# One core, an attention layer and two expert banks: the shared expert's first group a turn sooner in attention's last turns

## The chip, the cores and the metric

The kernel runs on one core of a Trainium2 chip as one program in one launch. The metric is device time in microseconds (us) from start to end of the program. The median of three runs of the kernel before is 1517.06 us.

## What is computed

One layer of a language-model tower over 128 sequences of 128 tokens (16384 tokens, width 128): a token table with sine rows for the numbers, a layer norm, attention whose eight heads are mixed before and after the softmax, a second layer norm, and a feed-forward part with a shared expert and two banks of eight experts (capacity 1280 rows each):

```python
h = table[x]
h = h + attention(layernorm(h))                 # heads mixed before and after softmax
x2 = layernorm(h).reshape(16384, 128)
y = gelu(x2 @ Ws1 + bs1) @ Ws2 + bs2            # shared expert
y = y + bank(x2, Wr_sp, W1_sp, W2_sp, ...)      # top-1 of 8 experts, capacity 1280
y = y + bank(x2, Wr_fq, W1_fq, W2_fq, ...)
out = h + y
```

## The kernel before, in words

The program has four blocks, each ended by a barrier of all engines: `setup` (table and folded attention matrices), `attention` (with routing, and the shared expert for the first groups), `experts` (both banks, 80 groups of 256 rows) and `shared_ffn` (the rest of the shared expert, and the gathering of the answers).

Attention takes one sequence of 128 tokens, a *tile*, per turn `k`; there are 128 tiles. Every engine has its own `step(i, k)` and runs it for the turns in order, so the order of instructions on an engine is the order of the code in `step`, turn after turn. A tile goes through a pipeline that is several turns deep. In turn `k`:

- PE (TensorE) makes the scores of tile `k` (L1021), turns the probabilities of tile `k-3` (L1029, into the one PSUM buffer `ps_ut`), multiplies the turned probabilities of tile `k-4` with its values `u` (L1061, into `ps_o`), and makes the values of tile `k-3` (L1072, into `ps_ut` again).
- ACT (ScalarE) copies `ps_ut` out twice a turn, as `u` (L1137) and as turned probabilities `probT` (L1152), and takes the exponentials (L1128).
- DVE (VectorE) masks and maximizes the scores, takes the reciprocal of the sums (L1245), adds the result of tile `k-4` to the residual stream `h_sb` (L1320) and takes its statistics, and does the routing in batches of eight tiles. The counting matrix product of the routing (L1006, L1008, PE, turn 130 for tiles 112 to 119 and turn 138 for 120 to 127) goes into `ps_o`; DVE reads it with L1254 (`counts`), and the next L1061 on PE waits for that read (semaphore `cum_out`).
- POOL (GpSimd) normalizes the exponentials (L932) and sends the routed rows to memory (L740).

The turns 128 to 147 only drain this pipeline. To fill them, eight groups of 256 tokens of the *shared expert* (`HEAD = 8`) are done there. A group `n` passes four kinds of work: DVE normalizes it (L1355), PE turns it (L1088), ACT makes its high part `xT_hi` (L1177) and DVE its low part `xT_lo` (L1376); PE multiplies it up with 12 products (L1097 to L1099, "up"); ACT takes the gelu (L1184, with a table load ahead of the first); PE multiplies it down (L1108, "down"), and DVE adds it to `h_sb` (L1382). Ahead of the first group DVE splits the shared expert's first weights into a high and a low part (L1368, L1371); `ws1_hi` and `ws1_lo` lie in the buffer `w_hi[0]`, `w_lo[0]` of the attention.

Which part is done at the end of which turn is set by three tables of turn to stages: `AFTER` for PE, `BESIDE` for ACT, `BEHIND` for DVE. In stage `n` PE turns group `n`, then multiplies group `n-1` up, then group `n-2` down; ACT makes `xT_hi` of group `n` and the gelu of group `n-1`; DVE normalizes group `n+1`, waits for ACT's `xT_hi` of group `n` and makes its `xT_lo`, and adds group `n-2`. DVE's waiting line is

```python
dve.wait_ge(S["head_xhi"], n + 1)
```

and everything of the next turn on DVE stands behind it. The split of the first routed expert's weights (`split_expert`, L267 and L269) is done by DVE in one of the last turns too; its result is first read by the experts block.

Of the kernel before, what the change touches and what calls it, by code (L numbers as in the profile page):

```python
# [28 lines left out]
TILES = B * N // P  # L29
# [16 lines left out]
HEAD = 8  # L46
# [106 lines left out]
def build(nc, x, weight, num_value, is_num, Wq, Wkv, scale, mix_pre, mix_post, Wout, bout,  # L153
# [11 lines left out]
    with ExitStack() as whole:  # L165
# [18 lines left out]
        with ExitStack() as s:  # L184
            zeros = s.enter_context(nc.sbuf_tensor("zeros", [P, ZERO_ROWS, WIDE], F32))
            s_zeroed = s.enter_context(nc.semaphore("s_zeroed"))
            C = RouterConstants(lambda n, shape, dt=F32: s.enter_context(nc.sbuf_tensor(n, shape, dt)))
            mats = {n: s.enter_context(nc.sbuf_tensor(n, [P, H * D], F32R))
                    for n in ("M_hi", "M_lo", "N_hi", "N_lo")}
            masked = [s.enter_context(nc.sbuf_tensor(f"masked{k}", [P, H * N], F32)) for k in range(2)]  # L190
            off_diag = s.enter_context(nc.sbuf_tensor("off_diag", [P, N], I32))
            setup(nc, x, weight, num_value, is_num, Wq, Wkv, scale, mix_pre, mix_post, Wout,
                  bout, Wr_sp, br_sp, Wr_fq, br_fq, table, kept, sent, ident, ids, mats, masked, off_diag, h_sb, zeros, C, x2)
            attention(nc, banks[0], banks[2], first, C, table, sent, ident, h_sb, ids,
                      gates, norm2, x2, to_row, mats, masked, off_diag, zeros, s_zeroed, answers, s_cleared, turned, rows, s_in)
# [69 lines left out]
def split_expert(nc, dve, slot, s_hi, s_lo, count):  # L265

    nc.vector.tensor_copy(slot.w1_hi[:, :], slot.w1[:, :]).then_inc(s_hi, 1)  # L267
    dve.wait_ge(s_hi, count)
    nc.vector.tensor_tensor(slot.w1_lo[:, :], slot.w1[:, :], slot.w1_hi[:, :].bitcast(F32), ALU.subtract).then_inc(s_lo, 1)  # L269
# [475 lines left out]
def attention(nc, bank, shared, first, C, table, sent, ident, h_sb, ids, gates, norm2,  # L745
# [4 lines left out]
    with ExitStack() as s:  # L750
# [6 lines left out]
        def sem(name):  # L757
            return s.enter_context(nc.semaphore(name))
# [40 lines left out]
        ws1_hi, ws1_lo = w_hi[0][:, 0, 0:FC, :], w_lo[0][:, 0, 0:FC, :]  # L799


        AFTER = {129: (0,), 130: (1,), 131: (2,), 132: (3,), 136: (4,), 138: (5,), 139: range(6, HEAD + 2)}
        BEHIND = {129: (0,), 130: (1,), 131: (2,), 134: (3,), 137: (4,), 139: range(5, HEAD + 2)}
        BESIDE = {129: (0,), 131: (1,), 132: (2,), 133: (3,), 135: (4,), 137: (5,), 139: range(6, HEAD + 2)}
        names = ("head_w", "head_hi", "head_made", "head_turned", "head_xhi", "head_xlo", "head_up", "head_gelu",
                 "head_down", "head_out", "scored", "copied", "maxed", "expd", "rtot", "normed", "turned", "turn_out", "u_made", "u_out",
                 "pv", "h1", "w_made", "w_hi", "w_lo", "x_made", "x_turned", "xhi", "xlo", "first_stat", "first_rstd", "late_sine", "late_done", "stat1", "stat2",
# [2 lines left out]
        S = {n: sem("a_" + n) for n in names}  # L810
# [21 lines left out]
        def head_stages(k, at=None):  # L832
            return (AFTER if at is None else at).get(k, ())

# [280 lines left out]
        def _(act):  # L1115
# [7 lines left out]
            def step(i, k):  # L1123
# [46 lines left out]
                if k % BATCH == 1 and live(i, k - 17):  # L1170
                    need(act, S["gate_in"], batch(i, k - 17) + 1)
                    nc.scalar.activation(expo[:, :], work[:, :], ACT.Exp).then_inc(S["gate_exp"], 1)
                for n in head_stages(k, BESIDE):
                    if n < HEAD:
# [17 lines left out]
        def _(dve):  # L1192
# [46 lines left out]
            def step(i, k):  # L1239
# [111 lines left out]
                def head_norm(n):  # L1351
                    need(dve, S["head_turned"], n - 1)
                    for b in range(2):
                        t = 2 * n + b
                        ins = nc.vector.tensor_scalar(x1[n % 2][:, b * D:(b + 1) * D], h_sb[:, t * D:(t + 1) * D],  # L1355
                                                      norm2[:, 2 * t:2 * t + 1], norm2[:, 2 * t + 1:2 * t + 2],
                                                      ALU.subtract, ALU.mult)
                    ins.then_inc(S["head_made"], 1)

                if isinstance(i, int) and k == TILES:  # L1360

                    dve.wait_ge(first.loaded, 64)
                    split_expert(nc, dve, first, first.s_hi, first.s_lo, 1)
                for n in head_stages(k, BEHIND):
                    if n == 0:
                        dve.wait_ge(S["scored"], TILES)
                        dve.wait_ge(S["head_w"], 48)
                        nc.vector.tensor_copy(ws1_hi, ws1).then_inc(S["head_hi"], 1)  # L1368
                        head_norm(0)
                        dve.wait_ge(S["head_hi"], 1)  # L1370
                        link.inc(nc.vector.tensor_tensor(ws1_lo, ws1, ws1_hi.bitcast(F32), ALU.subtract))  # L1371
                    if n + 1 < HEAD:
                        head_norm(n + 1)
                    if n < HEAD:
                        dve.wait_ge(S["head_xhi"], n + 1)
                        nc.vector.tensor_tensor(xT_lo[:, n % 4, :], ps_w[n % 2][:, 0:GROUP],  # L1376
                                                xT_hi[:, n % 4, :].bitcast(F32), ALU.subtract).then_inc(S["head_xlo"], 1)
                    if 0 <= n - 2 < HEAD:
                        m = n - 2
                        h = h_sb[:, m * GROUP:(m + 1) * GROUP]  # L1380
                        dve.wait_ge(S["head_down"], m + 1)
                        nc.vector.tensor_tensor(h, ps_ut[:, m % 2 * 512:m % 2 * 512 + GROUP], h, ALU.add).then_inc(S["head_out"], 1)  # L1382
# [66 lines left out]
            dve.wait_ge(S["late_sine"], 1)  # L1449
            late_rows(4)  # L1450
            pipelined(dve, step, BODY, FIRST, LAST, LEAD, END, link, VCHAIN)
            link.wait()

# [402 lines left out]
```

## Time and profile before

| | us |
|---|---|
| median of 3 runs | 1517.06 (1516.76 to 1518.32) |
| the profiled execution's own time | 1517.9 |
| its span, first to last instruction | 1516.2 |
| PE busy in the span | 1473.0 (97%) |
| ACT / DVE / POOL busy | 1153.2 / 1051.4 / 969.1 |

The time of an execution is its span and 1.7 us around it. The profiled execution is 0.8 us above the median. The kernel's first 60 us are setup, attention ends at about 1057 us, the experts at about 1333 us. A row of the timeline is: start, busy time, engine, line, operation, output and inputs, count, and in brackets how long the engine was idle before and what released it. Rows of one line that follow each other are merged.

### The profile page before, as it was taken

The numbers are of one execution on the slowest core, as the hardware profiler recorded it, in microseconds if no ns is written. First come the engines' busy times: TensorE is split into PE (matmuls) and PEld (weight loads), VectorE is DVE, ScalarE is ACT, GpSimd is POOL, SyncE is SP. The second block draws the span as 40 slices with busy tenths as digits, with TensorE's granted clock in tenths as the row PEclk, the third lists the DMA queues.
The fourth block names the chain that finished last, engine by engine and source line by source line (L and its number), as shares of the span: only waits on it lengthen the run. The fifth ranks groups of instructions, "written<-read, shape, count | busy, mean of one in ns | idle before, by whom it ended". The sixth has DMA issues, their size and how long they took to land. (4 is left out here: it accounts for less than half of the span.)

```text
span 1516.2 us, 33796 instructions
## 1 busy us (share of the span) xinstructions
PE 1473.0 (97%) x11128; PEld 1361.6 (90%) x11128; DVE 1051.4 (69%) x2810; ACT 1153.2 (76%) x3478; POOL 969.1 (64%) x997
## 2 busy tenths in 40 slices
PE   5789999999999999999999999998999999999999
PEld 3469999999999999999999999988999999999999
DVE  8877788788877787887887888764344333356665
ACT  6779888888888888888888888875555555555555
POOL 8475567888788788878878887664677556510000
PEclk9899999999999999999999999999999999999999
DMA  8214511211211111111111111012343224456665
GB/s 268 109 64 162 164 36 51 70 48 41 59 39 40 39 56 35 37 55 35 35 35 55 36 36 52 25 40 64 87 122 107 69 70 108 121 158 188 185 187 147
DMA packets 171503, 126.48 MB, mean 83 GB/s; under 512 B 30309, under 2 KB 154959, under 8 KB 171330
## 3 DMA queue, kind: packets, MB, share of 16 engines
q1 hardware_dynamic: 153794, 104.15, 23.2%
q0 software_dynamic: 17536, 20.17, 4.8%
q8 instruction: 91, 1.49, 0.4%
q14 instruction: 82, 0.67, 0.1%
HBM read 61.64 MB, written 78.66 MB: 93 GB/s over the span
## 5 line engine op out<-in xcount | busy, mean ns | idle before, releaser
L1128 ACT ACTIVATE expd<-masked,nmax 128x128 f32<-128x128 f32 x1024 | 396.0, 393 | 0.2 <-DVE nmax L1276 0.2
L932 POOL TENSOR_TENSOR prob<-expd,rtotal 128x1024 f32<-128x1024 f32 x128 | 243.2, 1900 | 128.6 <-DVE rtotal L1245 127.1
L1265 DVE COPY_PREDICATED masked<-off_diag,ps_s 128x1024 f32<-128x1024 int32 x128 | 175.1, 1368 | 143.3 <-PE ps_s L1021 143.3
L1061 PE MATMUL ps_o<-u,probT 128*128 128x128 f32 x2048 | 249.1, 275 | 0.0
L1061 PEld LDWEIGHTS ps_o<-u,probT 128*128 128x128 f32 x2048 | 239.1, 191 | 0.0
L1128 ACT ACTIVATION_READ_ACCUMULATOR expd<-masked,nmax 128x1 f32 x1024 | 196.8, 192 | 0.0
L1137 ACT ACTIVATE u<-ps_ut 128x1024 f32<-128x1024 f32 x128 | 131.4, 1027 | 66.0 <-PE ps_ut L1072 66.0
L1152 ACT ACTIVATE probT<-ps_ut 128x1024 f32<-128x1024 f32 x128 | 131.5, 1027 | 44.7 <-PE ps_ut L1029 38.3
L1221 DVE TENSOR_TENSOR w_lo<-ps_w,w_hi 128x512 fp32r<-128x512 f32 x256 | 164.3, 681 | 1.5 <-ACT w_hi L1161 1.4
L1161 ACT ACTIVATE w_hi<-ps_w 128x512 fp32r<-128x512 f32 x256 | 146.3, 596 | 17.8 <-PE ps_w L1047 11.4
L1045 PE MATMUL ps_w<-xT_hi,M_hi 128*128 128x256 f32 x512 | 154.8, 302 | 2.7 <-DVE xT_lo L1215 2.4
L1276 DVE TENSOR_REDUCE nmax<-masked 128x8 f32<-128x1024 f32 x128 | 155.6, 1216 | 2.4
L740 POOL DMA_INDIRECT sent_fq<-x,to_row x128 | 126.4, 988 | 43.9 <-issue 38.4
L740 POOL DMA_INDIRECT sent_sp<-x,to_row x128 | 131.2, 1025 | 28.5 <-issue 23.9
L1784 ACT ACTIVATE sh_hid<-sh_ps_h,b 128x256 f32<-128x256 f32 x224 | 88.0, 476 | 75.1 <-PE sh_ps_h L1756 75.1
L1046 PE MATMUL ps_w<-xT_hi,M_lo 128*128 128x256 f32 x512 | 144.1, 281 | 0.0
L1047 PE MATMUL ps_w<-xT_lo,M_hi 128*128 128x256 f32 x512 | 144.0, 281 | 0.0
L949 POOL DMA_INDIRECT got<-table,gi x124 | 126.3, 1019 | 24.6 <-issue 12.5
L1029 PEld LDWEIGHTS ps_ut<-ident,prob 128*128 128x128 f32 x1024 | 115.6, 141 | 25.2 <-issue 15.5
L1029 PE MATMUL ps_ut<-ident,prob 128*128 128x128 f32 x1024 | 133.7, 273 | 3.3 <-ACT u L1137 3.3
L1648 POOL DMA_INDIRECT answers_fq<-res,tokens x80 | 81.1, 1014 | 54.5 <-DVE res L1627 37.5
L1765 PE MATMUL sh_ps_o<-w,sh_hid 128*128 128x128 f32 x896 | 109.0, 275 | 0.2 <-ACT sh_hid L1784 0.2
(252 smaller groups left out, 3868.8 us busy)
## 6 DMA issues: line engine op xcount, KB each, us to landing
turned<-x2T SPq DMA_DIRECT2D x32, 256.0 KB, 2.2
answers_sp<-zeros SPq DMA_DIRECT2D x16, 512.0 KB, 3.8
answers_fq<-zeros SPq DMA_DIRECT2D x16, 512.0 KB, 3.5
xT<-turned SPq DMA_DIRECT2D x56, 128.0 KB, 2.3
sh_back<-answers_sp SPq DMA_DIRECT2D x56, 128.0 KB, 2.3
sh_back<-answers_fq SPq DMA_DIRECT2D x56, 128.0 KB, 2.5
out<-res SPq DMA_DIRECT2D x56, 128.0 KB, 2.2
h_sb<-in_L_tok_weight SPq DMA_DIRECT2D x12, 512.0 KB, 5.4
```

Source lines behind the costliest of these rows:

```text
L740: nc.gpsimd.indirect_dma_start(sent[b], bass.IndirectOffsetOnAxis(ap=to_row[(t // BATCH) % 2][:, c:c + 1], axis=0), x2[:, t % 16, :], None ...
L932: nc.gpsimd.tensor_tensor(prob[k % 2][:, :].rearrange("p (g j) -> p g j", g=H), expd[k % 2][:, :].rearrange("p (g j) -> p g j", g=H), rtot ...
L1029: mm = nc.tensor.transpose(ps_ut[:, g * N:(g + 1) * N], prob[(k - 3) % 2][:, g * N:(g + 1) * N], ident[:, :])
L1045: nc.tensor.matmul(o, M_hi, xT_hi[:, m % 4, :], start=True, stop=False)
L1046: nc.tensor.matmul(o, M_lo, xT_hi[:, m % 4, :], start=False, stop=False)
L1047: mm = nc.tensor.matmul(o, M_hi, xT_lo[:, m % 4, :], start=False, stop=True)
L1061: mm = nc.tensor.matmul(ps_o[:, 0:D], probT[k % 2][:, g * N:(g + 1) * N], u[k % 2][:, g * D:(g + 1) * D], start=(g == 0), stop=(g == H - 1))
L1128: ins = nc.scalar.activation(expd[(k - 1) % 2][:, g * N:(g + 1) * N], masked[(k - 1) % 2][:, g * N:(g + 1) * N], ACT.Exp, bias=nmax[(k - 1 ...
L1161: nc.scalar.activation(w_hi[m % 2][:, :, 2 * q:2 * q + 2, :].rearrange("p b g j -> p g b j"), ps_w[q % 2][:, :].rearrange("p (g b j) -> p ...
L1221: nc.vector.tensor_tensor(dst, ps_w[q % 2][:, :].rearrange("p (g b j) -> p g b j", g=2, b=2), hi.bitcast(F32), ALU.subtract).then_inc(S["w ...
L1265: nc.vector.copy_predicated(masked[k % 2][:, :].rearrange("p (g j) -> p g j", g=H), off_diag[:, :].unsqueeze(1).to_broadcast([P, H, N]), p ...
L1276: nc.vector.tensor_reduce(nmax[k % 2][:, :], masked[k % 2][:, :].rearrange("p (g j) -> p g j", g=H), X_AXIS, ALU.max, negate=True).then_in ...
```

## The change

Stage 0 goes one turn up on all three engines (129 to 128). Stage 1 goes one turn up on PE (130 to 129) and on DVE (130 to 129), and one on ACT (131 to 130). All later stages stay. The split of the first expert's weights goes from the end of turn 128 to the end of turn 130 on DVE. The wait ahead of the shared weights' split asks for the scores of 126 tiles in place of 128 (the buffer that it overwrites is read last for tile 125).

```diff
-        AFTER = {129: (0,), 130: (1,), 131: (2,), 132: (3,), 136: (4,), 138: (5,), 139: range(6, HEAD + 2)}
-        BEHIND = {129: (0,), 130: (1,), 131: (2,), 134: (3,), 137: (4,), 139: range(5, HEAD + 2)}
-        BESIDE = {129: (0,), 131: (1,), 132: (2,), 133: (3,), 135: (4,), 137: (5,), 139: range(6, HEAD + 2)}
+        AFTER = {128: (0,), 129: (1,), 131: (2,), 132: (3,), 136: (4,), 138: (5,), 139: range(6, HEAD + 2)}
+        BEHIND = {128: (0,), 129: (1,), 131: (2,), 134: (3,), 137: (4,), 139: range(5, HEAD + 2)}
+        BESIDE = {128: (0,), 130: (1,), 132: (2,), 133: (3,), 135: (4,), 137: (5,), 139: range(6, HEAD + 2)}
...
-                if isinstance(i, int) and k == TILES:
+                if isinstance(i, int) and k == TILES + 2:
 
                     dve.wait_ge(first.loaded, 64)
                     split_expert(nc, dve, first, first.s_hi, first.s_lo, 1)
                 for n in head_stages(k, BEHIND):
                     if n == 0:
-                        dve.wait_ge(S["scored"], TILES)
+                        dve.wait_ge(S["scored"], TILES - 2)
```

DVE, from the residual of tile 125 (turn 129) to the routing counts (first instruction of turn 130). Before, stage 0 stood between them (L1368 to L1376: split of the shared weights, groups 0 and 1 normalized, low part of group 0):

```order
L1320 TENSOR_TENSOR h_sb<-ps_o,h_sb 128x128 [waits a_resid,a_pv]
L1331 BN_STATS stat<-h_sb 128x6 [waits a_h1]
L1341 BN_AGGR mv_1<-stat 128x2 [waits a_chain]
L1368 CAST w_hi<-got 128x512 [waits a_head_w,a_scored]
L1355 TENSOR_SCALAR x_0<-h_sb,norm 128x128 x2
L1371 TENSOR_TENSOR w_lo<-got,w_hi 128x512 [waits a_head_hi]
L1355 TENSOR_SCALAR x_1<-h_sb,norm 128x128 x2
L1376 TENSOR_TENSOR xT_lo<-ps_w,xT_hi 128x256 [waits a_head_xhi]
L1254 TENSOR_TENSOR counts<-ps_o,carry 128x144 [waits a_cum]
```

Now, with stage 1 between them (group 2 normalized, low part of group 1):

```order
L1320 TENSOR_TENSOR h_sb<-ps_o,h_sb 128x128 [waits a_resid,a_pv]
L1331 BN_STATS stat<-h_sb 128x6 [waits a_h1]
L1341 BN_AGGR mv_1<-stat 128x2 [waits a_chain]
L1355 TENSOR_SCALAR x_0<-h_sb,norm 128x128 [waits a_head_turned]
L1355 TENSOR_SCALAR x_0<-h_sb,norm 128x128
L1376 TENSOR_TENSOR xT_lo<-ps_w,xT_hi 128x256 [waits a_head_xhi]
L1254 TENSOR_TENSOR counts<-ps_o,carry 128x144 [waits a_cum]
```

The L1376 ahead of the counts is now that of group 1, not of group 0; stage 0 stands where the first expert's split stood, a turn higher.

ACT, from the values of tile 125 (turn 129) on. Before:

```order
L1137 ACTIVATE u<-ps_ut 128x1024 [waits a_pv,a_u_made]
L1152 ACTIVATE probT<-ps_ut 128x1024 [waits a_pv,a_turned]
L1172 ACTIVATE expo<-work 128x128 [waits a_gate_in]
L1177 ACTIVATE xT_hi<-ps_w 128x256 [waits a_head_turned]
L1137 ACTIVATE u<-ps_ut 128x1024 [waits a_pv,a_u_made]
L1152 ACTIVATE probT<-ps_ut 128x1024 [waits a_pv,a_turned]
L1137 ACTIVATE u<-ps_ut 128x1024 [waits a_pv,a_u_made]
L1143 ACTIVATE x2T<-ps_x 128x512 [waits a_kept0,a_logit,a_x2_turned]
L1177 ACTIVATE xT_hi<-ps_w 128x256 [waits a_head_turned]
L1184 ACT_TABLE_LOAD
```

Now, from the same place:

```order
L1177 ACTIVATE xT_hi<-ps_w 128x256 [waits a_head_turned]
L1137 ACTIVATE u<-ps_ut 128x1024 [waits a_pv,a_u_made]
L1152 ACTIVATE probT<-ps_ut 128x1024 [waits a_pv,a_turned]
L1172 ACTIVATE expo<-work 128x128 [waits a_gate_in]
L1137 ACTIVATE u<-ps_ut 128x1024 [waits a_pv,a_u_made]
L1152 ACTIVATE probT<-ps_ut 128x1024 [waits a_pv,a_turned]
L1177 ACTIVATE xT_hi<-ps_w 128x256 [waits a_head_turned]
L1184 ACT_TABLE_LOAD
L1184 ACTIVATE masked<-ps_s,bs_c 128x256 [waits a_head_up]
L1184 ACTIVATE masked<-ps_s,bs_c 128x256 x3
L1137 ACTIVATE u<-ps_ut 128x1024 [waits a_pv,a_u_made]
L1143 ACTIVATE x2T<-ps_x 128x512 [waits a_kept0,a_logit,a_x2_turned]
```

The first L1177 (group 0) is now ahead of the values of tile 125 in place of those of tile 126; the second (group 1), with the gelu table and the first gelu, is ahead of the values of tile 127 in place of behind them.

On PE the turning of group 0 moves ahead of the probabilities of tile 126, and the turning of group 1 with the 12 up products of group 0 moves from behind the turn 130 to ahead of it: ahead of the counting product (L1006, L1008), the probabilities of tile 127 and L1061 of tile 126. The order on POOL and SP is the same.

## Rows read from the trace of the kernel before

**Rows 1.** Busy time by stretch: us, each engine's busy, PEclk, DMA share, GB/s

```profile
1004.00:1026.60 22.60, 18.73 (x147) 16.79 (x146) 14.98 (x52) 14.56 (x35) 14.20 (x13) 1.00 0.15 48
1026.60:1057.00 30.40, 28.98 (x251) 28.17 (x251) 12.82 (x49) 16.32 (x38) 17.90 (x19) 1.00 0.16 45
```

**Rows 2.** Timeline of PE alone, turns 130 and 131

```profile
1015.95 0.43 PE L1008 MATMUL ps_o<-chosen,ones 128*128 128x128 bf16 x8
1017.53 1.06 PE L1029 MATMUL ps_ut<-ident,prob 128*128 128x128 f32 x8 [1.15 <-ACT u L1137]
1018.43 1.95 PE L1061 MATMUL ps_o<-u,probT 128*128 128x128 f32 x16
1020.13 0.71 PE L1072 MATMUL ps_ut<-N_hi,xT_hi 128*128 128x512 f32 x2
...
1021.61 0.60 PE L1080 MATMUL ps_x<-ident,x 128*128 128x128 f32 x4
1022.05 0.38 PE L1088 MATMUL ps_w<-ident,x 128*128 128x128 f32 x2
1022.19 0.36 PE L1097 MATMUL ps_s<-xT_hi,w_hi 128*128 128x256 f32 x1
...
1023.70 1.95 PE L1061 MATMUL ps_o<-u,probT 128*128 128x128 f32 x16
1025.48 0.38 PE L1088 MATMUL ps_w<-ident,x 128*128 128x128 f32 x2
1026.63 0.35 PE L1097 MATMUL ps_s<-xT_hi,w_hi 128*128 128x256 f32 x1 [0.76 <-ACT masked L1184]
```

**Rows 3.** Timeline of PE, the first instruction of the experts block

```profile
1057.86 0.63 PE L1554 MATMUL ex_ps_x<-ident,rows 128*128 128x128 f32 x4 [0.85 <-PEq L750]
```

**Rows 4.** Timeline of ACT, turns 129 to 131

```profile
1009.83 1.02 ACT L1137 ACTIVATE u<-ps_ut 128x1024 f32<-128x1024 f32 x1 [0.25 <-PE ps_ut L1072]
...
1016.08 0.38 ACT L1177 ACTIVATE xT_hi<-ps_w 128x256 fp32r<-128x256 f32 x1 [2.77 <-PE ps_w L1088]
1016.36 1.02 ACT L1137 ACTIVATE u<-ps_ut 128x1024 f32<-128x1024 f32 x1
1018.63 1.02 ACT L1152 ACTIVATE probT<-ps_ut 128x1024 f32<-128x1024 f32 x1 [1.25 <-PE ps_ut L1029]
1021.81 1.03 ACT L1137 ACTIVATE u<-ps_ut 128x1024 f32<-128x1024 f32 x1 [2.16 <-PE ps_ut L1072]
...
1023.21 0.39 ACT L1177 ACTIVATE xT_hi<-ps_w 128x256 fp32r<-128x256 f32 x1
...
1024.91 1.57 ACT L1184 ACTIVATE masked<-ps_s,bs_c 128x256 f32<-128x256 f32 x4
```

**Rows 5.** Timeline of DVE, ends of turns 128 to 130

```profile
1009.17 0.39 DVE L267 CAST w_hi<-w 128x512 fp32r<-128x512 f32 x1
...
1014.64 0.41 DVE L1368 CAST w_hi<-got 128x512 fp32r<-128x512 f32 x1
...
1016.59 0.42 DVE L1376 TENSOR_TENSOR xT_lo<-ps_w,xT_hi 128x256 fp32r<-128x256 f32 x1
1016.92 0.30 DVE L1254 TENSOR_TENSOR counts<-ps_o,carry 128x144 f32<-128x144 f32 x1
...
1023.63 0.42 DVE L1376 TENSOR_TENSOR xT_lo<-ps_w,xT_hi 128x256 fp32r<-128x256 f32 x1 [1.89 <-ACT xT_hi L1177]
```

**Rows 6.** Timeline of POOL, the last probabilities and the last batch's first send

```profile
1011.31 1.93 POOL L932 TENSOR_TENSOR prob<-expd,rtotal 128x1024 f32<-128x1024 f32 x1
...
1043.39 0.98 POOL L740 DMA_INDIRECT sent_sp<-x,to_row  x1 [4.23 <-DVE to_row L1435]
```

**Rows 7.** Timeline of PE, first turns of attention

```profile
84.15 0.44 PE L987 MATMUL ps_x<-ident,x 128*128 128x128 f32 x2 [2.10 <-DVE x L1208]
```

**Rows 8.** Busy time by stretch: the same twelve products at two granted clocks

```profile
72.85:74.26 1.41, 1.41 (x13) 1.36 (x11) 1.41 (x3) 0.51 (x1) 0.00 (x0) 1.00 0.41 166
85.69:88.20 2.51, 2.51 (x12) 2.51 (x13) 2.35 (x6) 0.60 (x1) 0.75 (x3) 0.56 0.00 0
```

## The prediction

> **What bounds the kernel now.** I read the busy times by stretch first, then the timelines of PE, ACT and DVE around attention's last turns, then the first row of the experts. PE is busy for 28.98 of the 30.40 us from 1026.6 on, but only for 18.73 of the 22.60 us before [rows 1]: 3.9 us of PE's time are lost there, and nowhere near. From 1026.6 to the end of the block PE runs the groups of the shared expert one behind the other, and the experts start 0.85 us after it, released by the block's barrier [rows 3]. So a shift of PE's work at 1026.6 is a shift of the whole rest: all that comes later stands behind PE in the same order as now. The routing of the last batch is no way around it, since its counting product (turn 138) lies on PE between two of these groups; POOL idles 4.23 us for its result [rows 6]. What the change is worth is therefore read at one instruction: the second "up" (group 1, L1097), which starts at 1026.63 [rows 2].
>
> Before it a loop through one PSUM buffer sets the pace: PE turns the probabilities, ACT copies them out, PE makes the values, ACT copies them out, and PE may turn the next. While ACT copies the values PE has nothing to do; the reader sees it as the 1.15 us ahead of 1017.53, released by ACT's `u` [rows 2].
>
> **What the change does there, step by step.** All times below are on the clock of the profiled execution.
>
> *Turn 128.* Stage 0 takes the split's place, so the cast of the shared weights starts at 1009.17 in place of 1014.64 [rows 5]. From that cast to ACT's `u` behind group 0's high part there are 1.72 us (1014.64 to 1016.36) [rows 4, 5]: ACT stands at L1177 until DVE has normalized and PE has turned group 0 (the wait of 2.77 us). The same chain now ends at 1009.17 + 1.72 = 1010.89. There waits the `u` of tile 125, which ran at 1009.83 [rows 4]: **1.06 us late**. The `u` of tile 126 was held in the same way before. So the stall is not removed, it goes one tile up.
>
> *Turn 129.* PE's next turning of probabilities starts when `u` is out: 1010.89 + 1.02 + 0.15 (from the end of `u`, 1017.38, to 1017.53 [rows 2, 4]) = 1012.06. Then 0.90 and 1.70 to the values (1017.53 to 1018.43 to 1020.13), 1.48 for the values (to 1021.61), 0.14 for turning group 1 (1022.05 to 1022.19), 1.51 for the up products of group 0 (to 1023.70), and 0.43 for the counting products [rows 2]: PE is ready for the probabilities of tile 127 at 1018.22. ACT's `u` of tile 126 is out well before (the values are made by 1016.3, and no L1177 stands ahead of it any more). Before, they were turned at 1017.53: **0.69 us late**. The up products were to fill PE's wait; they are longer than it.
>
> *Turn 130, the new wait.* DVE now stands at the end of turn 129 before the low part of group 1, and waits for ACT's high part of group 1, which ACT does in turn 130 behind `probT` of tile 127. Behind the waiting instruction on DVE are the routing counts, L1254, and PE's L1061 of tile 126 waits for these counts. This is a chain PE, ACT, DVE, PE: probabilities at 1018.22; `probT` 1.10 later (1017.53 to 1018.63), 1019.32; its end 1.02 later less 0.10 (the next one starts that much sooner, 1016.36 against 1016.08 + 0.38), 1020.24 for the high part; 0.42 to DVE (1023.21 to 1023.63), 1020.66; 0.33 to the counts (1016.59 to 1016.92), 0.30 for them, and 0.03 for the hand-over as from ACT to DVE: 1021.32 [rows 2, 4, 5]. PE could have started L1061 at 1018.22 + 0.90 = 1019.12. **PE stands 2.2 us**. In the kernel before the same wait for group 1's high part cost DVE 1.89 us (before 1023.63 [rows 5]), but behind it then lay nothing that PE needed.
>
> *Turn 131.* Values of tile 127: 1021.32 + 1.70 = 1023.02; `u` 1.68 later (1020.13 to 1021.81), 1024.70. ACT is free: the gelu of group 0, now ahead of `u`, ends at 1020.24 + 1.70 + 1.57 = 1023.51 [rows 4]. L1061 of tile 127: 1024.70 + 1.03 + 0.15 = 1025.88 (1023.70 before); group 2 turned 1.78 later, 1027.66; the second up 0.14 later, 1027.80. The 0.76 us that it waited for the first gelu are gone [rows 2]. Against 1026.63 this is **+1.17 us**.
>
> *What moves at no cost.* The split of the first expert's weights (a cast of 0.39 us [rows 5] and a subtraction) now lies on DVE between tile 126's statistics and the end of the routing of tiles 112 to 119, while DVE would wait for L1061 of tile 127; its reader is the experts block, 30 us later [rows 3]. Without that cover it would cost its own length, about 1 us. The reciprocal of tile 127 stands behind stage 0 now, at 1009.17 + 2.28 (1014.64 to 1016.92) = 1011.45; POOL's product then ends at about 1013.7 in place of 1013.24 [rows 6], and PE reads it at 1018.2. Tile 127's statistics come some 2 us later, so do POOL's eight sends of tiles 112 to 119; behind them POOL has its 4.23 us of waiting [rows 6]. SP's queue is the same, and its writes only follow the later copies. The lowered count in the wait costs nothing: that wait is over in either form.
>
> Sum: turn 128 +1.06, of which the wait for counting and ACT leaves +0.69 at turn 130; the new wait +2.2; less the 0.76 and some slack in turn 131: +1.2. The profiled span of 1516.2 would be 1517.4, its own time of 1517.9 would be 1519.1; it lies 0.8 above the median. On the median: 1517.06 + 1.17 = **1518.2 us**. I take 0.2% (3.0 us) as what a measurement of this kernel can tell from no change, so the forecast is "the same", on the slow side.
>
> **Rivals.**
> *The wait on the counts is covered.* If the counts come as early as before, PE goes on at 1019.12, values at 1020.82, `u` could start at 1022.50 but stands behind the gelu until 1023.41; L1061 of tile 127 at 1024.59, the second up at 1026.51: 0.1 us gained, 1516.9. If ACT let `u` pass too, the second up would come at 1025.60, 1516.0. For it: these turns hold 3.9 us of idle PE [rows 1]. Against it: the order on DVE and on ACT, where neither instruction can pass. Chance 0.18.
> *The end doesn't follow.* If something that the change doesn't move set the start of the experts, the time stays at 1517.1. Against it: the barrier row names nothing else than the block's end [rows 3]. Chance 0.06.
> *TensorE's clock falls.* After a wait of 2.10 us at 84.15, a short product and another wait [rows 7] the granted clock in the next rows was 0.56, near the level of 1.2 GHz, and twelve products took 2.51 us that take 1.41 at 2.4 GHz [rows 8], 1.1 us more. The new wait of 2.2 us with the 0.8 us ahead of L1061 of tile 127 has that shape. It decides if the clock falls at both waits: 1.2 + 2 x 1.1 = +3.4 us, 1520.4, slower; at one of them 1519.3. Against it: PE is idle for 3.9 of 22.6 us in these turns already and keeps 1.00 [rows 1], and between the two new waits it works for 3.8 us without a break. Chance 0.07, 0.04 of it for both.
> The Trainium skill says the same of the cause (TensorE: Matmul & The Clock Gate, "The HAM clock gate"): the halved clock is the default, sustained activity lifts it, and an idle engine gets it back. [...]
>
> **How the numbers follow.** Forecast 0.69: +1.2, by the length of the new wait +0.5 to +2. Range: from 1516.2, inside the first rival, to 1519.6, above one fall of the clock and the upper end of the forecast; what is left out is the two falls and the full gain. Faster by over 0.2% would need more than 3.0 of the 3.9 us: 0.02. Slower by over 0.2%: two falls and a little for what I don't see, 0.05. The same: 0.93.
>
> **What would show it.** Right: ACT's L1177 at about 1010.6 with `u` right behind; the first L1097 at 1016.3; L1254 near 1021.0 in place of 1016.92, and PE's L1061 at 1021.3 with some 2.1 us of waiting that name L1254; no wait ahead of the second L1097, at about 1027.8; the experts' first row 1.2 us later, and every stretch after it as long as now. Wrong: L1254 before 1019; the second L1097 before 1026.6; an unchanged start of the experts with a shifted L1097; or a PEclk under 1.00 between 1019 and 1030.

## The result, and the profile after

| | before | after |
|---|---|---|
| median of 10 runs each, us | 1517.18 (1516.73 to 1519.63) | 1522.14 (1519.38 to 1525.13) |
| ratio of after to before | | 1.003 [1.002, 1.004] |
| the profiled execution's own time | 1517.9 | 1519.74 |
| its span | 1516.2 | 1518.0 |

The change costs about 5 us, 0.33%. By the forecast's own bound of 0.2% that is slower, where it said the same, and it lies above the end of its range. The profiled execution is one of the shorter ones; it is 1.8 us above that of before and the medians differ by 5.0, so the section after this looks at more executions.

The busy times by stretch of the changed kernel, to be read beside [rows 1]; the third stretch is that of the one L1061 below:

```profile
1004.00:1026.60 22.60, 17.44 (x121) 15.50 (x120) 13.39 (x47) 13.32 (x32) 13.52 (x13) 0.92 0.04 10
1026.60:1057.00 30.40, 29.02 (x254) 28.37 (x255) 13.28 (x51) 16.85 (x39) 17.82 (x19) 1.00 0.20 57
1020.38:1023.72 3.34, 3.34 (x16) 3.34 (x17) 1.55 (x10) 2.04 (x5) 0.00 (x0) 0.51 0.02 5
```

Turns 128 to 131 hold less of PE's work in the same 22.6 us (17.44 for 18.73), and the granted clock, 1.00 before, is 0.92: for 3.34 us it was 0.51, the level of 1.2 GHz.

PE's timeline of these turns in the changed kernel, which answers to [rows 2, 3]:

```profile
1004.48 1.06 PE L1029 MATMUL ps_ut<-ident,prob 128*128 128x128 f32 x8 [0.41 <-ACT u L1137]
...
1011.03 1.06 PE L1029 MATMUL ps_ut<-ident,prob 128*128 128x128 f32 x8 [1.48 <-ACT u L1137]
...
1015.27 0.36 PE L1097 MATMUL ps_s<-xT_hi,w_hi 128*128 128x256 f32 x1
...
1017.15 1.07 PE L1029 MATMUL ps_ut<-ident,prob 128*128 128x128 f32 x8
1020.38 3.59 PE L1061 MATMUL ps_o<-u,probT 128*128 128x128 f32 x16 [2.15 <-DVE counts L1254]
1023.72 0.71 PE L1072 MATMUL ps_ut<-N_hi,xT_hi 128*128 128x512 f32 x2
...
1026.52 2.02 PE L1061 MATMUL ps_o<-u,probT 128*128 128x128 f32 x16 [0.72 <-issue]
...
1028.52 0.36 PE L1097 MATMUL ps_s<-xT_hi,w_hi 128*128 128x256 f32 x1
...
1059.76 0.63 PE L1554 MATMUL ex_ps_x<-ident,rows 128*128 128x128 f32 x4 [0.85 <-PEq L750]
```

The reader is to see three things. The wait for the counts is there, 2.15 us, and names DVE's L1254. The second up (1028.52) starts without a wait. And the 16 products L1061 behind the wait take 3.59 us, where the same 16 take 1.95 in [rows 2].

ACT and DVE in the changed kernel, to be read beside [rows 4, 5]:

```profile
1009.59 0.39 ACT L1177 ACTIVATE xT_hi<-ps_w 128x256 fp32r<-128x256 f32 x1 [1.06 <-PE ps_w L1088]
1009.87 1.02 ACT L1137 ACTIVATE u<-ps_ut 128x1024 f32<-128x1024 f32 x1
...
1019.18 0.38 ACT L1177 ACTIVATE xT_hi<-ps_w 128x256 fp32r<-128x256 f32 x1
```

```profile
1014.67 0.57 DVE L1355 TENSOR_SCALAR x<-h_sb,norm 128x128 f32<-128x128 f32 x2
1019.59 0.42 DVE L1376 TENSOR_TENSOR xT_lo<-ps_w,xT_hi 128x256 fp32r<-128x256 f32 x1 [4.35 <-ACT xT_hi L1177]
1019.93 0.30 DVE L1254 TENSOR_TENSOR counts<-ps_o,carry 128x144 f32<-128x144 f32 x1
...
1024.01 0.29 DVE L1320 TENSOR_TENSOR h_sb<-ps_o,h_sb 128x128 f32<-128x128 f32 x1 [2.04 <-PE ps_o L1061]
...
1024.76 0.40 DVE L267 CAST w_hi<-w 128x512 fp32r<-128x512 f32 x1
1025.19 0.69 DVE L269 TENSOR_TENSOR w_lo<-w,w_hi 128x512 fp32r<-128x512 f32 x1
```

DVE stands 4.35 us at the low part of group 1, with the counts behind it. The first expert's split lies where PE was late anyway.

Executions reach turn 128 at different times (between 1004.2 and 1007.2 in the profiles below). The differences are there by 130 us, at the end of setup and attention's first turns, where the granted clock differs between executions too; from 200 to 1000 us it is 1.00 in all of them. So from here on every profile is measured from its own turn 128, the L1029 that stands first in the block above.

### The profile page after: what moved, and what is told of

It is laid out like the page before. It is cut to its first block and busy times, and to the rows that moved or that the text cites. A ratio compares the mean times of both kernels' runs of the same rounds, so it can differ in the third digit from the quotient of the medians.

```text
span 1518.0 us, 33796 instructions
## 1 busy us (share of the span) xinstructions
PE 1475.5 (97%) x11128; PEld 1363.2 (90%) x11128; DVE 1051.0 (69%) x2810; ACT 1152.4 (76%) x3478; POOL 969.1 (64%) x997
## 5 line engine op out<-in xcount | busy, mean ns | idle before, releaser
L1061 PE MATMUL ps_o<-u,probT 128*128 128x128 f32 x2048 | 250.8, 276 | 2.9 <-DVE counts L1254 2.2
L1061 PEld LDWEIGHTS ps_o<-u,probT 128*128 128x128 f32 x2048 | 240.6, 193 | 3.3 <-issue 3.3
L1029 PEld LDWEIGHTS ps_ut<-ident,prob 128*128 128x128 f32 x1024 | 115.7, 141 | 24.0 <-issue 14.4
L1029 PE MATMUL ps_ut<-ident,prob 128*128 128x128 f32 x1024 | 133.8, 274 | 2.4 <-ACT u L1137 2.4
```

What stands on the lines that cost most here:

```text
L1029: mm = nc.tensor.transpose(ps_ut[:, g * N:(g + 1) * N], prob[(k - 3) % 2][:, g * N:(g + 1) * N], ident[:, :])
L1061: mm = nc.tensor.matmul(ps_o[:, 0:D], probT[k % 2][:, g * N:(g + 1) * N], u[k % 2][:, g * D:(g + 1) * D], start=(g == 0), stop=(g == H - 1))
```

## The experiments

The table gives the length of four stretches, from the timelines of PE, in us: from turn 128's L1029 to the second up; from there to the experts' first instruction; from that to the experts' first down product (L1575 in the kernel before); and from there to the last product of the program. Ratios and their intervals are against the kernel before on the same chip.

| version | to second up | to experts | to first down | to the last | ratio |
|---|---|---|---|---|---|
| before | 21.10 | 31.23 | 5.14 | 446.36 | |
| before, again (e11_look_before) | 21.09 | 31.23 | 5.27 | 446.53 | |
| the change | 24.04 | 31.24 | 5.12 | 446.35 | 1.003 [1.002, 1.004] |
| the change, again (e0_again) | 24.09 | 31.24 | 6.11 | 446.46 | 1.0033 [1.0021, 1.0045] |
| the change, a third time (e7_look) | 24.08 | 31.24 | 6.11 | 446.37 | one run |
| e1_fill | 25.27 | 31.23 | 6.37 | 446.42 | 1.0024 [1.0015, 1.0033] |
| e2_counts | 20.96 | 31.26 | 5.15 | 446.51 | 1.0003 [0.9994, 1.0012] |
| e4_stall | 23.09 | 31.23 | 5.82 | 446.61 | 1.0034 [1.0021, 1.0048] |
| e5_fill8 | 22.48 | 31.25 | 6.51 | 446.43 | 1.0015 [1.0007, 1.0024] |
| e6_stage0 | 21.11 | 31.23 | 5.53 | 448.65 | 1.0003 [0.9994, 1.0012] |
| x_early | 20.01 | 31.23 | 6.10 | 446.49 | 0.9999 [0.9990, 1.0007] |
| e8_early_fill | 20.01 | 31.23 | 5.15 | 446.35 | 0.9994 [0.9985, 1.0003] |
| e9_fill_both | 22.47 | 31.24 | 5.13 | 446.60 | 1.0017 [1.0008, 1.0026] |
| e10_before_fill | 21.09 | 31.23 | 5.13 | 446.50 | 1.0000 [0.9991, 1.0009] |

The second and the last stretch never differ by more than 0.3 us but for one execution; what the versions differ in from turn 128 on lies between turn 128 and the second up, and in the first microseconds of the experts.

### The change again (e0_again), and a third time (e7_look)

No edit.

> The changed kernel once more, unchanged, on the same chip as the next three. Theory A (the 2.15 us wait of PE for the routing counts costs 1.2 us by itself, and TensorE's clock falls behind it, for 1.6 us in the profiled execution and more in others): 1519 to 1525 us again, and a profile in which a stretch of some 3.4 us or more behind 1018 us has a granted clock near 0.5. Theory B (the clock costs 1.6 us and the other 2 us of the median come from a later block, the start of the experts or of the shared part): the time between the second up product and the end differs from that of the kernel before by 2 us or more in a slow execution.

> The changed kernel unchanged, for a third profile. Theory A (the wait for the counts lets the clock fall): again 0.50 behind the wait, L1061 of tile 126 about 3.6 us. Theory B (the fall depends on how the windows of the clock lie against the program): no fall there in this one, or one at another place, and the second up less than 2 us behind that of the kernel before.

Measured: 1522.63 us (1520.66 to 1524.54, 6 runs) against 1517.83, and 1521.68 in the one run of the third. L1061 of tile 126, the first row from e0_again, the second from e7_look:

```profile
1020.09 3.61 PE L1061 MATMUL ps_o<-u,probT 128*128 128x128 f32 x16 [2.15 <-DVE counts L1254]
```

```profile
1021.22 3.41 PE L1061 MATMUL ps_o<-u,probT 128*128 128x128 f32 x16 [2.15 <-DVE counts L1254]
```

The busy times by stretch of e0_again, in turn 130 and at the experts' start:

```profile
1020.09:1023.35 3.26, 3.26 (x16) 3.26 (x17) 1.55 (x10) 2.06 (x5) 0.00 (x0) 0.53 0.02 5
1061.20:1064.80 3.60, 3.60 (x19) 3.60 (x19) 0.52 (x2) 1.08 (x3) 0.00 (x0) 0.53 0.90 232
```

What follows: the wait and the fall behind it come in all three profiles, 2.94 to 2.99 us in the first stretch. In two of them the clock falls a second time, behind the waits at the experts' start (0.85 and 0.78 us), and that stretch is 0.97 us longer (6.11 for 5.14). Theory A holds in both runs. Behind the second up e0_again is 1.1 us longer than the kernel before, half of what theory B asked for; its profiled execution was its shortest.

### The low part put back behind the counts (e2_counts)

```diff
-        BEHIND = {128: (0,), 129: (1,), 131: (2,), 134: (3,), 137: (4,), 139: range(5, HEAD + 2)}
+        BEHIND = {128: (0,), 130: (1,), 131: (2,), 134: (3,), 137: (4,), 139: range(5, HEAD + 2)}
```

From the changed kernel: DVE's stage 1 goes back to the end of turn 130. All else of the change stays.

> The changed kernel with one table entry put back: DVE's stage 1 in turn 130 in place of 129, so the routing counts are read ahead of DVE's wait for group 1's high part; PE and ACT as changed. Theory A: the 2.15 us wait is gone, L1061 of tile 126 starts 0.7 us later than in the kernel before, the first gelu still holds the values of tile 127, the clock stays at 1.00, and the time is 1516.9 to 1517.1, as before. Theory B: it stays above 1519, since the later block is not touched. If the 1.5 us wait ahead of the probabilities of tile 126 is what lets the clock fall, it stays above 1518.5 with a low clock.

Measured: 1518.56 us against 1517.83 (medians of 11 and 22 runs). PE in this version:

```profile
1019.74 1.95 PE L1061 MATMUL ps_o<-u,probT 128*128 128x128 f32 x16
...
1025.14 2.02 PE L1061 MATMUL ps_o<-u,probT 128*128 128x128 f32 x16 [1.60 <-issue]
...
1027.13 0.36 PE L1097 MATMUL ps_s<-xT_hi,w_hi 128*128 128x256 f32 x1
```

There is no wait for the counts and no fall, and the second up comes at 20.96, 0.14 sooner than before. The 1.60 us ahead of tile 127's L1061 are spent while ACT, with the gelu of group 0 ahead of it, still copies `u` of that tile (the row names no releaser, but the copy ends at 1025.03); the granted clock behind them is 1.00. This is theory A; its 1516.9 to 1517.1 meant "as before", and before is 1517.83 here. So one entry of one table, DVE's stage 1 ahead of the counts, makes some 4 of the 4.8 us; the early up products, ACT's early stages and the moved split together can't be told from no change.

### Stage 0 alone moved (e6_stage0)

```diff
-        AFTER = {128: (0,), 129: (1,), 131: (2,), 132: (3,), 136: (4,), 138: (5,), 139: range(6, HEAD + 2)}
-        BEHIND = {128: (0,), 129: (1,), 131: (2,), 134: (3,), 137: (4,), 139: range(5, HEAD + 2)}
-        BESIDE = {128: (0,), 130: (1,), 132: (2,), 133: (3,), 135: (4,), 137: (5,), 139: range(6, HEAD + 2)}
+        AFTER = {128: (0,), 130: (1,), 131: (2,), 132: (3,), 136: (4,), 138: (5,), 139: range(6, HEAD + 2)}
+        BEHIND = {128: (0,), 130: (1,), 131: (2,), 134: (3,), 137: (4,), 139: range(5, HEAD + 2)}
+        BESIDE = {128: (0,), 131: (1,), 132: (2,), 133: (3,), 135: (4,), 137: (5,), 139: range(6, HEAD + 2)}
```

> The changed kernel with stage 1 put back on all three engines (turn 130 on PE and DVE, 131 on ACT); stage 0 a turn up and the split two turns down, as in the change. Theory A (stage 1 on DVE ahead of the counts makes the whole loss): no wait for counts, ratio 0.9995 to 1.0010, the hold of ACT at L1177 one tile earlier. Theory B (the earlier stage 0, by ACT's hold of tile 125's values, has a part in the loss): ratio over 1.0010.

Measured: 1518.78 us against 1518.05, and 21.11 to the second up, as before. That is theory A, though the interval reaches 1.0012 and so a little into theory B: the stall of ACT at L1177 goes one tile up and costs what it cost there. The profiled execution lost 2.3 us in the shared expert's products at the end (448.65) at a granted clock of 1.00; no other profile shows that, and its cause is open.

### The wait made in another way (e4_stall)

```diff
+                if isinstance(i, int) and k == TILES + 2:
+                    for spare in (w_lo[1][:, 0, 0:FC, :], w_lo[1][:, 0, FC:, :], w_lo[1][:, 1, 0:FC, :],
+                                  w_lo[1][:, 1, FC:, :], w_hi[1][:, 0, 0:FC, :]):
+                        nc.vector.tensor_tensor(spare, ws1, ws1_hi.bitcast(F32), ALU.subtract)
```

From the kernel before: five spare subtractions on DVE ahead of the counts of turn 130, into buffers that nothing reads any more. The order of everything else is that of before.

> The kernel before, with five spare subtractions on DVE (128x512, into buffers that are dead by then) ahead of the routing counts in turn 130: some 3.0 us, so that PE's L1061 of tile 126 starts about 1.9 us later, and nothing else of the change. Theory A: the wait of some 2 us behind the two of 1.2 us lets the clock fall here too; 1.9 us for the wait and 1.6 or more for the clock, 1520.5 to 1523, with a spread of some us. Theory B: the wait alone, 1519.0, as narrow as before. If the changed kernel's earlier up products (a long busy stretch ahead of the wait) are part of the cause, the clock stays at 1.00 and it is 1519.0 too.

Measured: 1522.95 us (1520.88 to 1523.64, 5 runs) against 1517.83. PE in this version (the counts are L1258 here, the experts' first product L1558):

```profile
1020.43 2.02 PE L1061 MATMUL ps_o<-u,probT 128*128 128x128 f32 x16 [1.78 <-DVE counts L1258]
...
1028.69 0.36 PE L1097 MATMUL ps_s<-xT_hi,w_hi 128*128 128x256 f32 x1 [0.75 <-ACT masked L1184]
...
1064.05 0.44 PE L1558 MATMUL ex_ps_x<-ident,rows 128*128 128x128 f32 x2 [1.02 <-DMA rows<-sent_sp]
```

What follows: a wait of 1.78 us for the counts, put into the kernel before, costs as much over its runs as the whole change. In the one execution that was profiled, the shortest of the five, the clock did not fall behind it: +1.99 to the second up, and +0.68 where a load of rows came late (1.02 us of waiting for 0.36 before). So the time is that of theory A and the profile that of theory B. Whether the others had a fall there isn't seen.

### The wait filled with spare products (e1_fill, e5_fill8)

```diff
+FILL_WAIT = 8
...
+                    if isinstance(i, int) and k == TILES + 2:
+                        for _ in range(FILL_WAIT):
+                            nc.tensor.matmul(ps_w[0][:, 256:256 + P], ident[:, :], ident[:, :], start=True, stop=True)
```

From the changed kernel: spare products behind L1029 of tile 127, in PE's wait; 16 of them in e1_fill, 8 in e5_fill8. Lines behind them are numbered 4 higher (L1065 is L1061).

> The changed kernel with 16 spare products of the identity (128x128, into columns of ps_w that nobody reads) on PE behind the turned probabilities of tile 127, some 1.9 us inside the 2.15 us wait; the wait for the counts itself stays. Theory A: the clock stays at 1.00 there, the time falls from 1522 to about 1518.2 (1.2 above the kernel before, which is the wait alone), and the spread of 6 us narrows. Theory B: no more than 1.6 us are given back, 1520 or more. A third, that the spare products themselves delay the probabilities or the counts, would show as L1061 of tile 126 later than 2.2 us behind its place.

> The changed kernel with 8 spare products of the identity with itself on TensorE right behind the probabilities of tile 127 (L1029), in the wait for the counts. By the rows of the 16-product run (32 entries in 3.74 us) they take about 1.87 us, which is shorter than the wait of 2.15 us: PE is busy in the wait, and nothing ends later. They compute nothing that is used. Theory A (the wait lets TensorE's clock fall, and the fall makes up most of the loss): no fall in turn 130, L1061 of tile 126 takes about 1.95 in place of 3.6 us, second up 1.2 after that of the kernel before, time about 1.2 to 2.2 above the kernel before, ratio 1.0008 to 1.0015. Theory B (the loss lies in the wait and what it pushes back, the clock is by the way): as the changed kernel, ratio 1.003. Theory C (a later start of the experts meets a late load and a fall there, whatever turn 130 does): L1061 back at 1.95, but some 1 us more lost behind 1059, ratio 1.0015 to 1.0025.

The 16 products of e1_fill (1521.96 us against 1517.83) were mis-sized: they are 32 entries and 3.74 us, longer than the wait, and put 4.49 us between the starts of L1030 and L1065 of that turn (18.88, 23.37), where the change has 3.23 (17.15, 20.38). That is the third case of its text, so its time can't decide between A and B. All the same the ratio is no higher than that of the change. PE in e1_fill:

```profile
1011.16 1.28 PE L1030 MATMUL ps_ut<-ident,prob 128*128 128x128 f32 x8 [1.48 <-ACT u L1141]
1012.24 3.40 PE L1065 MATMUL ps_o<-u,probT 128*128 128x128 f32 x16
...
1019.79 3.74 PE L1034 MATMUL ps_w<-ident 128*128 128x128 f32 x32
```

No fall in turn 130, but in this execution one behind the wait of 1.48 us for tile 126 (3.40 us for L1065's 1.95). The 8 products of e5_fill8 fit:

```profile
1017.32 1.07 PE L1030 MATMUL ps_ut<-ident,prob 128*128 128x128 f32 x8
1018.23 1.95 PE L1034 MATMUL ps_w<-ident 128*128 128x128 f32 x16
1020.55 2.02 PE L1065 MATMUL ps_o<-u,probT 128*128 128x128 f32 x16 [0.37 <-DVE counts L1258]
...
1027.12 0.36 PE L1101 MATMUL ps_s<-xT_hi,w_hi 128*128 128x256 f32 x1
```

L1065 starts where it started without them (15.91 behind turn 128's first row; 15.90 in the change), since the counts are no earlier. But it takes 2.02 us, and the second up comes at 22.48 in place of 24.04 to 24.09. That is the clock's share of the first stretch, 1.6 us; the other 1.4 (22.48 less 21.10) are the order of the work. Time: 1520.19 us against 1518.05, +2.1 where the change has +4.8. The ratio, 1.0015, is the end of theory A and the start of theory C, and the profile is that of C: L1065 is back at about 1.95, and another 1.4 us are lost at the experts' start (6.51 for 5.14), where the clock falls again (0.51) and the wait for a load of rows is 0.1 us longer. C's reason for it, the later start of the experts, is not borne out: x_early below starts them sooner and has the fall too.

### Spare products at the experts' start too (e9_fill_both, e10_before_fill)

```diff
                     mm.then_inc(S["turned"], 1)
+                    if group(i, k) == -1:
+                        for _ in range(3):
+                            nc.tensor.matmul(ps_o[1][:, 256:256 + P], ident[:, :], ident[:, :], start=True, stop=True)
```

Three spare products in the experts, behind the turning of the first group, added to e5_fill8 (e9_fill_both) and to the kernel before (e10_before_fill).

> The changed kernel with the 8 spare products in turn 130's wait and the 3 at the experts' start; they compute nothing that is used. What is left is the change's own wait, without falls of the clock behind it. Theory A (the forecast's sum was right for the order of the work, and falls of the clock make up what was missing): second up 22.4 to 22.5 behind turn 128's L1029 (21.10 before), L1558 to the first down product 5.1 to 5.3 us, time 1.2 to 1.5 above the kernel before, ratio 1.0007 to 1.0011. Theory B (something else of the change costs time behind attention's last turns): 1.0015 or more.

> The kernel before with the 3 spare products at the experts' start, which compute nothing that is used. Theory A (the fall at the experts' start happens in some executions of every version, the kernel before among them): a part of the executions gain 1 us, ratio 0.9994 to 0.9999. Theory B (the kernel before never has it): 1.0000 within its interval, or slower by what the products add, 0.1 us.

Measured: 1519.88 us and 1517.98, both against 1517.94. The profile of e9_fill_both shows the clock at 1.00 from 1000 to 1080: 22.47 to the second up and 5.13 to the first down product, so +1.36 to that point on the kernel before. Its median is +1.9, and its interval (+1.2 to +3.9 us) holds the 1.4 of theory A and the bound of theory B; the median alone does not part them. For the kernel before the three products change nothing that can be measured: theory B of that run fits as well as A.

### A version without the stall (x_early, e8_early_fill)

```diff
-        AFTER = {129: (0,), 130: (1,), 131: (2,), 132: (3,), 136: (4,), 138: (5,), 139: range(6, HEAD + 2)}
+        AFTER = {128: (0,), 130: (1,), 131: (2,), 132: (3,), 136: (4,), 138: (5,), 139: range(6, HEAD + 2)}
...
+                if isinstance(i, int) and k == TILES:
+                    dve.wait_ge(S["scored"], TILES - 2)
+                    dve.wait_ge(S["head_w"], 48)
+                    nc.vector.tensor_copy(ws1_hi, ws1).then_inc(S["head_hi"], 1)
+                    head_norm(0)
+                    dve.wait_ge(S["head_hi"], 1)
+                    link.inc(nc.vector.tensor_tensor(ws1_lo, ws1, ws1_hi.bitcast(F32), ALU.subtract))
+                    head_norm(1)
...
```

From the kernel before: only what ACT's L1177 waits for goes a turn up (DVE's normalization of groups 0 and 1, PE's turning of group 0), with the first expert's split two turns down; L1177 and all low parts stay in their turns. e8_early_fill adds the three spare products at the experts' start.

> From the kernel before: DVE's normalization of groups 0 and 1 with the split of the shared weights at the end of turn 128, PE's turning of group 0 there too, the first expert's split at the end of turn 130; ACT's high part of group 0, DVE's low part, and all of stage 1 stay where they were. ACT then finds group 0 turned when it comes to L1177 in turn 129, and the 2.77 us for which it held u of tile 126 go. Theory A (PE's loop through the values sets the pace; what is taken from ACT's hold comes back at the second up, and no wait for counts is made): second up about 1 us sooner, time about 1 us below the kernel before, ratio 0.9990 to 0.9997, no fall of the clock in turns 128 to 131. Theory B (the gain is eaten by the wait for the gelu ahead of the second up, 0.76 us before): second up within 0.3 us, ratio 0.9997 to 1.0003.

> The version with the early normalization (groups 0 and 1 normalized and group 0 turned in turn 128, the rest as in the kernel before) and 3 spare products of the identity with itself on TensorE at the experts' start, behind the turning of the first group (L1555), in the wait of 0.79 us for its low part. They compute nothing that is used, and take about 0.7 us by the 0.234 us each of the 16-product run. Theory A (the clock's fall at the experts' start follows from the two waits there, and gave the version's gain back): no fall between 1055 and 1062, L1555 to the first L1576 5.1 to 5.3 in place of 6.10 us, second up 20.0 behind turn 128's L1029, ratio 0.9985 to 0.9996. Theory B (the fall there has nothing to do with the wait): as without the products, 0.9999.

Measured: 1517.81 us against 1518.05, and 1517.89 against 1517.94. PE in x_early, and its stretch at the experts' start:

```profile
1024.51 0.36 PE L1097 MATMUL ps_s<-xT_hi,w_hi 128*128 128x256 f32 x1 [0.76 <-ACT masked L1184]
```

```profile
1057.80:1061.40 3.60, 3.60 (x20) 3.60 (x19) 0.43 (x1) 1.84 (x5) 0.00 (x0) 0.53 0.98 247
```

The second up comes 1.09 us sooner, as theory A has it, in both profiles (20.01). In x_early's execution the clock falls at the experts' start and takes 0.96 of it back; with the three products it doesn't (5.15). By the runs neither is measurably faster than the kernel before: both intervals hold 1, and x_early's ratio of 0.9999 is the one that its theory B gave. That the products kept the clock up in e8_early_fill is likely but not shown by one profile, since the fall doesn't come in every execution without them. Both versions are 4 to 5 us below the change.

### The kernel before again (e11_look_before)

> The kernel before unchanged, for a second profile. Theory A (TensorE's clock stays up in turns 128 to 131 without the wait for the counts): PEclk 1.00 from 1003 to 1055 and 21.1 us from turn 128's L1029 to the second up, as in the first profile. Theory B (the first profile was a lucky one): a fall there too.

Measured: 1517.05 us; 21.09 to the second up, the clock at 1.00 from 1000 to 1080: theory A.

## Why the prediction was wrong

Times of after are given on before's clock, that is plus the 1.05 us by which its execution reached turn 128 sooner.

- *Turn 128, right.* ACT is held at L1177 one tile sooner; `u` of tile 125 starts at 1010.92 (forecast 1010.89).
- *Turn 129, right.* The probabilities of tile 126 are turned at 1012.08 (1012.06), those of tile 127 at 1018.20 (1018.22).
- *Turn 130, the new wait, right.* The counts at 1020.98 (1020.99), L1061 at 1021.43 (1021.32), the wait 2.15 us (2.2).
- *Turn 131, wrong at its first term.* "Values of tile 127: 1021.32 + 1.70": from L1061 to the values it took 3.34 us (1020.38 to 1023.72). This is the step that failed: the sum took the products behind the new wait at the length that they have at 2.4 GHz, and behind the wait the granted clock was 0.51, the level of 1.2 GHz. The second up came at 1029.57 in place of 1027.80; of the 1.77 us, 1.64 are this term. Without the fall the order of the work costs 1.30 (24.04 less 21.10 less 1.64), or 1.38 in e5_fill8: the sum's +1.17 was 0.1 to 0.2 short.
- *The 0.76 us for the gelu gone, right; the split at no cost, right as far as e2_counts and e6_stage0 tell:* both hold it, at 1.0003. Its rows lie behind a wait of DVE for PE.
- *The end follows PE, right to the experts' first row* (31.23 and 31.24), so that rival is out. Behind it "every stretch after it as long as now" was wrong: two of three profiles lose 0.97 us at the experts' start. The forecast had no term for that.
- *The rival with the counts covered* is what e2_counts is: 0.14 us sooner at the second up for the 0.1 of the text. It needed an edit that the change did not have.
- *The rival with the clock* is what happened, and it had 0.07. The clock fell behind the first of its two waits only (behind the second L1061 takes 2.02 us). Its price was 1.1 us a fall, from twelve products in a stretch with a mean of 0.56 [rows 8]; this one cost 1.64. Its arguments against failed: that PE was idle for 3.9 of 22.6 us and kept 1.00 [rows 1] told of waits of at most 1.2 us in turns 128 to 130, not of one of 2.15; and the 3.8 us of work ahead of the wait did not keep the clock up. The wait named in [rows 7], 2.10 us, was the nearest row in length, and behind it stood 0.56. The forecast left out two more rows of the kernel before, both in setup: waits of 2.97 us (at 37.25) and 2.02 us (at 54.58), each with half clock behind it (the same two products L626 take 1.13 us ahead of the second wait and 2.06 behind it; the granted clock from 56 to 58 us is 0.50). So after the clock first rose, near 31 us (four products L626 take 3.68 us at 27.92 and 1.98 at 32.18), all three of before's waits of 2 us or more were followed by half clock, and the longest that was not is the 1.78 us at the start of `shared_ffn`:

```profile
50.58 1.13 PE L626 MATMUL ps_t<-mixed,wvT 128*128 128x512 f32 x2
...
54.58 0.70 PE L590 MATMUL ps_a<-freq,numT 16*128 16x512 f32 x2 [2.02 <-DVE h_sb L696]
55.21 2.06 PE L626 MATMUL ps_t<-mixed,wvT 128*128 128x512 f32 x2
...
1334.95 0.35 PE L1754 MATMUL sh_ps_h<-sh_xT_hi,w_hi 128*128 128x256 f32 x1 [1.78 <-PEq L1469]
```

A new wait of 2.2 us lies with those that fell: by these rows a fall behind it should have had a large chance, not 0.07.

That an idle engine gets the halved clock back, as the Trainium skill states (TensorE: Matmul & The Clock Gate, "The HAM clock gate"), the trace of after shows too: 0.51 behind the wait. It came behind a shorter wait than that section leads one to expect, and there the measurement decides.

The sum that fits: +1.3 for the order, +1.64 for the fall in turn 130, +0.97 for one at the experts' start in some executions, 2.9 to 3.9 us. The medians are 4.8 to 5.0 apart. About 1 us is not in the stretches from turn 128 on of any of the three profiles. Two profiled executions show where it can lie: e7_look (1521.68) is 4.63 us longer than e11_look_before (1517.05); 2.99 are in the first stretch, 0.84 at the experts' start, -0.15 in the other two together, and 0.96 ahead of turn 128, where both kernels run the same instructions and the two profiles of the kernel before differ by 1.16. So in this pair the last piece is not shown to be the change's. The mean granted clock, 0.9934 over the 19 executions listed of the change and 0.9953 over the 78 of before, fits further falls but doesn't price them: among before's own executions those at 0.994 are only 1.0 us longer than those at 0.997 (medians 1518.15 and 1517.16). The cause of the last 1 us is open, and so is whether the fall at the experts' start comes more often with the change: in the profiles without spare products there, before (twice), e2_counts and e6_stage0 have it in none of four, the other versions in five of seven.

## What to carry to other kernels

When a wait is moved ahead of other work on an in-order engine, look for who reads what stands behind it: here a low part that nobody needed early stood ahead of the counts that PE needed at once, and putting that one entry back took away some 4 of the 4.8 us. A new wait on TensorE can cost its length and then the products behind it at half clock; look in the trace, setup included, for the longest wait that kept 1.00 and the shortest that didn't (in before 1.78 and 2.02 us), and take the price from there. Spare products in the wait tell the two costs apart without moving any other work, as long as they are shorter than the wait.

## What had not been expected of the hardware

- The same wait doesn't always end in the same clock. Behind the 2.02 us in setup the clock fell in before and in e2_counts (2.01 us there), and stayed at 1.00 in e5_fill8 and e9_fill_both, where L626 takes 1.13 us behind it. The 1.48 us ahead of the probabilities of tile 126 (the change, e0_again, e7_look, e1_fill, e2_counts, e5_fill8, e6_stage0, e9_fill_both) were followed by 1.00 seven times and by this stretch of e1_fill once:

```profile
1011.90:1015.20 3.30, 3.30 (x17) 3.30 (x16) 1.49 (x3) 1.22 (x2) 2.79 (x3) 0.50 0.01 3
```

- Two short waits were followed by a fall at times: at the experts' start 0.85 us and then 0.57 to 0.79, with 0.6 to 0.8 us of work between them, were followed by a granted clock of 0.50 to 0.53 in five of eleven profiles, and in none of the three with spare products in the second. Three profiles are too few to show that the spare products are the reason.
- A product of the identity with itself (128x128, f32) stands in the trace as two entries, 0.117 us each (3.74 us for 32).
